# A windowed attention block with two norms: the inner norms' variance goes through DRAM, the first head's weights are loaded by themselves, and several steps change places

**Trace summary.** How to read it: one execution, slowest core, us unless ns; L and a number is a source line. 1 busy time by engine, 2 the same in 40 slices (tenths; PEclk the granted TensorE clock), 3 DMA queues, 4 the chain that set the end, 5 groups by cost and what they waited for, 6 DMA issues and landing times.

```text
span 521.9 us, 8995 instructions; the slowest of 8 cores (517.0 to 521.9 us)
## 1 busy us (share of the span) xinstructions
PE 479.8 (92%) x2872; PEld 414.5 (79%) x2872; DVE 318.6 (61%) x857; ACT 297.3 (57%) x627; POOL 289.9 (56%) x358
## 2 busy tenths in 40 slices
PE   4588899988889889999999999999999999999992
PEld 3477788877878779998888888888888888888991
DVE  7879999999899662264364437444743464242433
ACT  3489999999789674543544353435434444434441
POOL 5798888887566115553555364536453644464450
PEclk9699999999899999999999999999999999999996
DMA  8644455443224413011001101110200020001010
GB/s 185 182 112 97 111 136 134 127 126 106 68 58 104 111 36 79 1 41 41 0 25 47 41 0 49 32 41 1 66 15 23 2 62 1 0 1 40 2 41 23
DMA packets 33180, 30.85 MB, mean 59 GB/s; under 512 B 5515, under 2 KB 27403, under 8 KB 33133
## 3 DMA queue, kind: packets, MB, share of 16 engines
q1 hardware_dynamic: 33133, 30.27, 22.3%
HBM read 16.15 MB, written 6.89 MB: 44 GB/s over the span
## 4 chain that ended last, share of the span: by engine, by line
PE 72%; DVE 13%; DMA 5%; issue 4%; POOL 3%; SPq 2%; ACT 1%; DVEq 0%; POOLq 0%
PE bank L752 27%; PE bank L765 26%; DVE conv L1007 4%; PE bank L658 4%; PE bank L691 3%; DVE nscore L1049 3%; DMA room<-room 3%; PE bank L628 2%; DMA z<-in_wpt 2%; PE bank L641 2%; PE bank L723 2%; PE bank L589 1%; PE bank L615 1%; PE bank L728 1%; DVE room L1034 1%
## 5 line engine op out<-in xcount | busy, mean ns | idle before, releaser
L1296 POOL TENSOR_TENSOR room<-x_in,h_hi 128x504 fp32r<-128x504 f32 (+2 forms) x112 | 140.1, 1251 | 156.9 <-ACT x_in L932 83.7
L929 ACT ACTIVATE h_hi<-bank,vecs 128x504 fp32r<-128x504 f32 (+2 forms) x112 | 72.0, 643 | 170.8 <-PE bank L752 170.8
L765 PE MATMUL bank<-h_hi,w2h 128*128 128x504 f32 (+2 forms) x224 | 82.9, 370 | 0.1
L765 PE MATMUL bank<-room,w2h 128*128 128x504 f32 (+2 forms) x224 | 82.9, 370 | 0.0
L765 PE MATMUL bank<-h_hi,w2l 128*128 128x504 f32 (+2 forms) x224 | 82.8, 370 | 0.0
L932 ACT ACTIVATE x_in<-bank,vecs 128x504 f32<-128x504 f32 (+2 forms) x112 | 71.1, 635 | 0.0
L658 PE MATMUL bank<-vt,probt 98*98 98x98 f32 x576 | 62.5, 252 | 0.0
L878 ACT ACTIVATE prob<-nscore,nmax 98x196 f32<-98x196 f32 x144 | 57.9, 452 | 6.0 <-DVE nmax L1049 5.0
L752 PE MATMUL bank<-room,w1h 128*128 128x504 f32 x192 | 59.9, 393 | 0.0
L658 PEld LDWEIGHTS bank<-vt,probt 98*98 98x98 f32 x576 | 57.1, 168 | 0.4 <-issue 0.2
L628 PE MATMUL bank<-room 128*98 128x392 f32 x72 | 31.9, 443 | 23.4 <-DVE nmax L1049 14.3
(11 more groups left out here) (133 smaller groups left out, 903.0 us busy)
## 6 DMA issues: line engine op xcount, KB each, us to landing
x_in<-in_xa SPq DMA_DIRECT2D x12, 294.0 KB, 4.3
room<-room SPq DMA_DIRECT2D x24, 147.0 KB, 2.5
room<-room SPq DMA_DIRECT2D x36, 98.0 KB, 2.0
relu_d<-relu SPq DMA_DIRECT2D x18, 147.0 KB, 3.3
proj_in<-relu_d SPq DMA_DIRECT2D x9, 168.0 KB, 2.8
y<-in_xr SPq DMA_DIRECT2D x9, 168.0 KB, 2.9
out<-r SPq DMA_DIRECT2D x9, 168.0 KB, 2.4
y<-in_xr SPq DMA_DIRECT2D x6, 196.0 KB, 3.0
```

Source lines behind the costliest of these rows:

```text
L765: mm = pe.matmul(acc[c][:, 0:T], w[:, f, c * P:(c + 1) * P], x[:, (p * FB + f) % HRING, 0:T], start=f == 0 and n == 0, stop=f == FB - 1 an ...
L929: act.activation(h_hi[:, b % HRING, 0:T], hid[f % 2][:, 0:T], ACT.Gelu, bias=col("b1", f)).then_inc(a_g, 1)
L1296: pool.tensor_tensor(h_lo[:, b % HRING, 0:T], h_f[b % 3][:, 0:T], h_hi[:, b % HRING, 0:T].bitcast(F32), ALU.subtract).then_inc(g_hl, 1)
```

**Old kernel.**

| what | value |
|---|---|
| median of 3 runs (lowest to highest) | 521.31 us (521.27 to 521.93) |
| the profiled execution: its own time, span of its slowest core | 523.76 us, 521.9 us |
| spans of the 8 cores | 517.0 to 521.9 us |
| busy over the span: TensorE, VectorE, ScalarE, GpSimd | 479.8, 318.6, 297.3, 289.9 us |
| TensorE busy in 0 to 35 us; 35 to 165 (attention); 165 to 200 | 22.3; 114.0; 31.2 us |
| TensorE busy in 200 to 485 us (tiles); 485 to 522 | 284.88; 27.4 us |
| VectorE busy in 0 to 10, 10 to 20, 20 to 35 us | 6.80, 9.87, 10.87 us |
| granted TensorE clock, share of full speed, 35 to 500 us | 0.99 to 1.00 |
| queue's stacking DMA (98 KB), issue to landing; residual (168 KB) | 2.0 us; 2.9 us |
| GpSimd's power in the first norm; chain's first weight piece | 1.04 us; lands at 17.36 us |

**Computes.**

```python
def _layernorm_cf(x, w, b):              # over the 256 channels
    u = x.mean(1, keepdims=True)
    s = ((x - u) ** 2).mean(1, keepdims=True)
    return w * (x - u) / jnp.sqrt(s + EPS) + b

# x: (16, 256, 40, 40) float32, padded and cut into 14x14 windows (9 positions an image)
feat = chunks[0]                          # 4 heads of 64 channels, one after the other
for i in range(4):
    if i > 0: feat = feat + chunks[i]
    q, k, v = split(conv1x1(feat, Wqkv[i], bqkv[i]), [16, 32])
    q = depthwise_conv5x5(q, Wdw[i]) + bdw[i]
    attn = softmax(q^T k * SCALE + bias[i])
    feat = v attn^T
src2 = conv1x1(relu(concat(feats)), Wproj, bproj)
x = _layernorm_cf(src + src2, norm1_w, norm1_b)
h = conv1x1(gelu(conv1x1(x, Wfc1, bfc1)), Wfc2, bfc2)      # 256 -> 2048 -> 256
return _layernorm_cf(x + h, norm2_w, norm2_b)
```

**Change tried.** The inner norms (12 of 14) no longer turn their variance by matmuls. Two matmuls with the mean matrix give it on every partition; ScalarE copies one row, a DMA turns it to a column, GpSimd takes the power, a DMA stores it to DRAM and a third spreads it over all partitions. EPS is added in the sum of squares. The groups move to other blocks `f`, the projection to `f` 0 or 1; the next residual is loaded ahead of the store; the last tile's second sum lies in `y`, and its norm behind the loop. In the attention, only head 0's weights are loaded first; ScalarE issues two DMAs of turn 0; a unit is attended ahead of a turn's first scores; the first norm's spread comes a step later. VectorE's order follows.

```diff
+LN0_SPREAD = LN0 + 7            # before: its third group of matmuls at LN0 + 6
-PROJ_AT = FC2_LAG
-N2_AT, N1_AT = (5, 8, 11), (6, 9, 12)
-SQ2_AT, SQ1_AT = 7, 8
+PROJ_AT = 1, 0
+N1_AT, SQ1_AT = ((5, 8), (3, 6)), (6, 4)
+N2_AT, SQ2_AT = (4, 7), 5
...
+            def turn_variance(p, which):
+                w, T = which - 1, tokens(p)
+                await_(a_var[w], rows_before(p, which) + 1)
+                sp.dma_start(vcol[w][0:T // 4, :], rstd[w][0:1, 0:T].rearrange("o (q j) -> o q j", j=4)).then_inc(s_var[w], 16)
+            def store_rstd(p, which):
+                w, T = which - 1, tokens(p)
+                await_((g_p1, g_p2)[w], p + 1)
+                sp.dma_start(rstd_d[w, 0:T].rearrange("(q j) -> q j", j=4), rcol[w][0:T // 4, :]).then_inc(s_row[w], 16)
+            def spread_rstd(p, which):
+                w, T = which - 1, tokens(p)
+                await_(s_row[w], 16 * (rows_before(p, which) + 1))
+                sp.dma_start(rstd[w][:, 0:T], rstd_d[w:w + 1, 0:T].broadcast_to([P, T])).then_inc(s_rstd[w], 16)
...
-            sp.dma_start(wq[:, :, :].rearrange("p a b -> p (a b)"), wqkv[:, 0:QW]).then_inc(s_wq, 16)
+            sp.dma_start(wq[:, 0, :], wqkv[:, 0:QH]).then_inc(s_wq, 16)
...
+            for w, c, n in ((wq, 0, QH), (wk, QW, P), (wv, QW + HEADS * P, P)):
+                sp.dma_start(w[:, 1:HEADS, :].rearrange("p a b -> p (a b)"), wqkv[:, c + n:c + HEADS * n]).then_inc(s_heads, 16)
...
+                norms = [(c + 1, 1)] * (c + 1 < NTILES) + [(c - 1, 2)] * (1 <= c < NTILES)
+                for p, which in norms:
+                    turn_variance(p, which)
+                    store_rstd(p, which)
+                    spread_rstd(p, which)
+                if c + 2 < NTILES:
+                    await_(v_l1, steps_before(c + 1, 1, 11))
+                    residual(c + 2)
                 if c >= 1:
...
                         store_out(c - 1)
...
-                if c + 2 < NTILES:
-                    await_(v_l1, steps_before(c + 1, 1, 11))
-                    residual(c + 2)
...
-                else:
-                    for n in range(2):
-                        mm = pe.matmul(out[:, 0:T], mean_w[0:q, :], rdiag[which - 1][n][0:q, 0:T], start=n == 0, stop=n == 1)
+                if not direct(p, which):
+                    pe.matmul(out[:, 0:T], mean_w[:, :], tsum_hi[which - 1][:, 0:T], start=True, stop=False)
+                    mm = pe.matmul(out[:, 0:T], mean_w[:, :], tsum_lo[which - 1][:, 0:T], start=False, stop=True)
...
+                if s == LN0_SPREAD:
+                    stats(0, 2, 1)
+                if 0 <= s - ATTEND_LAG < UNITS:
+                    attend(s - ATTEND_LAG)
                 if 0 <= unit < UNITS and first:
                     scores(unit)
-                if 0 <= s - ATTEND_LAG < UNITS:
-                    attend(s - ATTEND_LAG)
...
+            def copy_variance(p, which):
+                w, T = which - 1, tokens(p)
+                act.wait_ge((p_l1, p_l2)[w], stats_before(p, which) + 2)
+                act.activation(rstd[w][0:1, 0:T], stats_bank(p, which)[0:1, 0:T], ACT.Copy).then_inc(a_var[w], 1)
...
-                for parts in ((3,), (4,), (5,), (6, 7), (8,), (9, 10)):
+                for parts in ((3,), (4, 5, 6)):
+                    if ln1:
+                        norm(p + 1, 1, *parts)
                     if ln2:
                         norm(p - 1, 2, *parts)
-                    if ln1:
-                        norm(p + 1, 1, *parts)
+                if p + 2 < NTILES:
+                    proj_split(p + 2, 0, 1)
                 if ln1:
-                    norm(p + 1, 1, 11, 12)
+                    norm(p + 1, 1, 8, 9, 10, 11, 12)
+                if ln2:
+                    norm(p - 1, 2, 8, 9, 10)
...
-                    if p >= 1 and f == N2_AT[1]:
+                    if p + 1 < NTILES and f == N1_AT[p > 0][1] + 2:
+                        rsqrt(p + 1, 1)
+                    if 1 <= p < NTILES and f == N2_AT[1] + 2:
                         rsqrt(p - 1, 2)
```

More of the change, by code:

```diff
@@ L103 @@
 LN0 = UNITS - 8
-LN0_PROJ, LN0_STATS, LN0_SQUARE, LN0_HALF = (LN0, LN0 + 1), (LN0 + 2, LN0 + 5, LN0 + 6), LN0 + 4, LN0 + 8
+LN0_PROJ, LN0_STATS, LN0_SPREAD, LN0_SQUARE, LN0_HALF = (LN0, LN0 + 1), (LN0 + 2, LN0 + 5), LN0 + 7, LN0 + 4, LN0 + 8
 LN0_VEC = {LN0 + 1: ("add0",), LN0 + 2: ("add1",), LN0 + 4: (3,), LN0 + 5: (4,), LN0 + 6: (5,),
            LN0 + 7: (6,), LN0 + 8: (8, 9), LN0 + 9: (10,), LN0 + 10: (11, 12)}
-PARTS_STEPS = (0, 1, 2, 7)
+PARTS_STEPS = (0, 1, 2)
 def direct(p, which):
@@ L120, in norm_steps @@
 def norm_steps(p, which):
-    return [n for n in range(13 if which == 1 else 11) if not (direct(p, which) and n in PARTS_STEPS)]
+    return [n for n in range(13 if which == 1 else 11) if n != 7 and not (direct(p, which) and n in PARTS_STEPS)]
 def steps_before(p, which, n=0):
@@ L128, in steps_before, with stats_before, rows_before @@
     return done + (0 if which == 1 else 2) + sum(1 for m in norm_steps(p, which) if m < n)
-def powers_before(p, which):
-    return sum(1 if direct(q, which) else 3 for q in range(p))
+def stats_before(p, which):
+    return sum(3 if direct(q, which) else 2 for q in range(p))
+def rows_before(p, which):
+    return sum(not direct(q, which) for q in range(p))
 FC2_LAG = 3
 HRING = FC2_LAG + 2
-PROJ_AT = FC2_LAG
-N2_AT, N1_AT = (5, 8, 11), (6, 9, 12)
-SQ2_AT, SQ1_AT = 7, 8
+PROJ_AT = 1, 0
+N1_AT, SQ1_AT = ((5, 8), (3, 6)), (6, 4)
+N2_AT, SQ2_AT = (4, 7), 5
 class Turn:
@@ L244, with build @@
 TM = max(tokens(j) for j in range(NTILES))
-def build(nc, xa, relu_d, xrs, wqkv, bias, w1t, w2t, wpt, vec, ident_in, outs):
+def build(nc, xa, relu_d, rstd_d, xrs, wqkv, bias, w1t, w2t, wpt, vec, ident_in, outs):
     ctx = ExitStack()
@@ L267, in build @@
         ident = eye[0:HALF, 0:HALF]
-        small = sb("small", [P, 12])
+        small = sb("small", [P, 8])
         mean_f = small[:, 0:1]
@@ L271, in build @@
         mean_w = sb("mean_w", [P, P], F32R)
-        ones, minus_half = small[:, 4:8], small[:, 8:12]
+        minus_half = small[:, 4:8]
         x_in = [sb(f"x_in{g}", [P, GROUP, N]) for g in range(GROUPS)]
@@ L325, in build @@
         vcol, rcol = both("vcol", [P, 4]), both("rcol", [P, 4])
-        rcol_hi, rcol_lo = both("rcol_hi", [P, 4], F32R), both("rcol_lo", [P, 4], F32R)
-        rdiag = [[sb(f"rdiag_{n}{w}", [P, TM], F32R) for n in ("hi", "lo")] for w in (1, 2)]
+        rstd = both("rstd", [P, TM])
         bank = [ctx.enter_context(nc.psum_tensor(f"bank{b}", [P, 512], F32)) for b in range(8)]
@@ L342, in build @@
         hid, acc, stat_bank = (bank[1], bank[3]), (front, qps), (bank[0], bank[2])
+        s_heads = sem("other_heads_weights_loaded")
         s_wq, s_vec, s_wk, s_wv = sem("wq_loaded"), sem("vecs_loaded"), sem("wk_loaded"), sem("wv_loaded")
@@ L371, in build @@
         g_p1, g_p2 = sem("norm1_rsqrt"), sem("norm2_rsqrt")
+        a_var, s_var, s_row, s_rstd = ([sem(f"{n}{w}") for w in (1, 2)] for n in ("variance_row", "variance_turned", "rstd_row", "rstd_spread"))
         def col(name, j=0):
@@ L390, in tap_in_psum, with last_r @@
             return padded(QROW * (k // 5) + k % 5)
+        def last_r(p):
+            return y if p == NTILES - 1 else r
         def proj_bank(p, c):
@@ L490, in block_k @@
                 await_(v_ks, t.chunks0 + CHUNKS)
-                for h in range(2):
+                for h in range(1 if t.t == 0 else 2):
                     rows = slice(64 * h, 64 * h + 64)
@@ L500, in stack_q @@
                 else:
-                    await_(s_set, 8)
+                    await_(s_set, 7)
                 for n, (row, part) in enumerate(((0, q_hi), (2, q_hi), (1, q_lo))):
+                    if t.t == 0 and n == 1:
+                        continue
                     if n != 1:
@@ L587, in q_product @@
                     pe.wait_ge(a_v, t.chunks0)
+                if t.head == 1 and t.g == 0:
+                    pe.wait_ge(s_heads, 48)
                 for p in pairs:
@@ L703, in stats @@
                 else:
-                    pe.wait_ge(steps, steps_before(p, which, (3, 5, 8)[step]))
+                    pe.wait_ge(steps, steps_before(p, which, ((3, 5, 8) if direct(p, which) else (3, 7))[step]))
                 if step == 0:
                     if p == 0 and which == 1:
-                        pe.wait_ge(s_set, 6)
+                        pe.wait_ge(s_set, 5)
                     if which == 1 and p == 1:
@@ L716, in stats @@
                         for kk in range(KT):
-                            mm = pe.matmul(out[:, 0:T], mean_w[:, :].bitcast(F32), kt3(y if which == 1 else r, T)[:, kk, :], start=kk == 0, stop=kk == KT - 1)
-                    else:
-                        pe.matmul(out[:, 0:T], mean_w[:, :], tsum_hi[which - 1][:, 0:T], start=True, stop=False)
-                        mm = pe.matmul(out[:, 0:T], mean_w[:, :], tsum_lo[which - 1][:, 0:T], start=False, stop=True)
-                elif step == 1:
```

(91 more changed lines are left out.)

21 lines of the change are left out of this document (8 added, 13 removed).

**Outcome.** The edit cost 2.1% of the run time.

The changed kernel is slower: 532.7 and 534.6 us in its undisturbed runs against 521.3 to 522.8 us of before, a ratio of 1.021 (95% interval 1.018 to 1.024). 509.0 us was predicted, with a range to 513.5.

A forecast was written before the change was run, and what follows sets the result against it. TensorE was taken to bound the kernel where most of the change acts, the tiled stage. The terms summed as 521.3 - 10.6 - 2 - 1.5 + 2 = 509.2 us; 509.0 us was predicted, range 504.5 to 513.5.

The forecast's parts named there:

- the chain of three transfers: Inner norms' round trip, about 18 us with VectorE's steps; some 25 us free from the second tile on, so no wait there.
- The size of the spread: Inner norms' transfers, the spread among them: about 2 to 2.5 us each plus issue.
- each inner norm: TensorE's queue in the tiled stage: each inner norm saves about 0.88 us, 12 of them 10.6 us.
- The first border: First, short tile: only about 15 us free for the round trip of about 18 us, so a wait of 2 us.
- the start: Before the tiles: first weight load cut to a quarter, transfers behind it move up; 2 us saved, an estimate.
- other moves: Attended unit taken ahead, moved first norm and the short last tile's wait: 1.5 us saved together.
- Taking one attended unit ahead: Attention, ahead of a head's first scores: fills part of 9.1 us spent waiting for stacked rows; within the 1.5 us.
- A wait of 2.2 us: Short last tile: TensorE's wait there, counted among the sources of the 1.5 us saving.
- The strongest way to be slower: All six tile borders: the round trip overruns by 4 us each, net 10 us more, 531 us; slower overall had chance 0.04.

**Why the prediction was wrong.**

**The main cause.** The change lost because the second norm's small turning transfer was issued 0.45 us behind the first norm's 252 KB spread in one queue. The spread took 4.0 to 6.9 us to land (medians of the cores), the turn landed behind it (GpSimd's power started 0.04 to 0.34 us after the spread's landing in 36 of 40 cases), and GpSimd, which works in order and also makes the low parts for the second products, stood still for it, up to 8.0 us. On the slowest core TensorE then waited 12.1 us in six pieces. Of the 40 such waits of GpSimd in the long tiles of the eight cores, the twelve of up to 5.17 us cost TensorE nothing, the five of 5.20 to 5.80 us cost it 0 to 0.8 us each, and the 23 of 6.11 us or more cost 1.1 to 3.0 us each. With the turn issued ahead of the spread and nothing else moved, the wait for GpSimd was gone (0 to 0.3 us on the eight cores), and the kernel took about 0.990 of the time before, where the change took 1.021 (each against the kernel of before on its own chip).

The failed step of the prediction is its judgement that the chain of three transfers, some 18 us long, fits a window of 25 us from the second tile on and so costs nothing there. The chain was priced for one norm, alone, and by its end. Two norms share the queue there, and what broke was not the end of the chain but an engine in the middle of it, which has other work behind the wait. The Trainium skill, DMA: Bandwidth & Descriptors, Queues, rings and completion order, says that a DMA engine consumes one queue's descriptors in ring order. The traces agree: issued 0.45 us behind the spread, the turn kept GpSimd waiting 7.80 us; issued 2.39 us ahead of it, 1.33 us.

**The size of the spread.** It was put at 2 to 2.5 us, near a stacking DMA of 98 KB (2.0 us), and landed in up to 9.0 us. Nearer rows stood in the view of transfers before: most loads of 256 KB of weights landed in 3.9 to 5.2 us. Reading 128 different rows of a weight tensor in place of the deviations, the same bytes landed in 2.6 to 4.2 us, and one row of that tensor read 128 times in 3.3 to 3.7 us. So neither the bytes nor the one place explain landings of 5 to 7 us. What makes the freshly stored row slow to read on most cores, and on a few not, stays open.

**The inner norms.** That each inner norm would save 0.88 us of TensorE's queue was right in mechanism and nearly in size: the eight one-column records are gone, and the matmul pair in their place costs what was said. In the five long tiles 8.8 us should have gone; the best cores of the later experiments took 237.9 us for them against 246.0, 8.1 us less. On the slowest core of the change the same stretch grew by 9.8 us: 18.6 us were lost, about 11.7 of them as waits for GpSimd. Most of the rest, about 4.7 us, are matmuls at the lower clock after a wait: 0.42 us apart and not 0.23.

**The first border.** A wait of 2 us was forecast for the first, short tile, and 3.5 to 5.4 us came, with slow matmuls behind it: the tile took 39.2 to 41.1 us against 36.4. The place was right, the size not. From the variance row's turn to the last split VectorE's steps ended 19.6 us later on the slowest core (207.76 to 227.38), the spread alone 7.5 of it; 18 us had been estimated. These are the queue's three issues and VectorE's first step behind them (start us, duration us):

```profile
207.76 0.93 SPq L469 DMA_DIRECT2D vcol<-rstd  x1
213.56 0.36 SPq L474 DMA_DIRECT2D rstd_d<-rcol  x1
215.07 0.35 SPq L479 DMA_DIRECT2D rstd<-rstd_d  x1
```

```profile
222.57 1.69 DVE L1219 TENSOR_TENSOR y<-y,rstd 128x1008 f32<-128x1008 f32 x1 [13.74 <-DMA rstd<-rstd_d]
```

Moving that norm two blocks earlier, with the turn ahead of the spread, did not help: the wait went to 1.3 us or less, and TensorE waited 2.5 to 2.9 us for the norm's first sums instead, behind the residual's load.

**The start and the tail.** 2 us were forecast for the start and 1.5 us for other moves. The first `fc1` began at 188.45 us and not 189.45 (medians of the cores), so 1.0 us came. The first weight wait changed by 1.4 us less to 0.1 us more, core by core, of 4.4 to 5.4 us before. Taking one attended unit ahead was to fill part of the wait for stacked rows. That wait fell from 5.5 to 10.0 us to 3.7 to 6.4 us, but the one for VectorE's softmax maxima rose from 13.3 to 16.9 us to 17.0 to 18.4, and both together stayed: 21.6 to 23.4 us on the cores before, 21.5 to 24.0 after. A wait of 2.2 us had been put down to an inner norm of the short last tile; it belongs to the direct norm after the loop, which the change keeps, and it was still 2.2 us.

**The strongest way to be slower** that the prediction named, an overrun at all six borders for 531 us, has about the right time, but it did not happen: the long wait stood at one border, and the rest of the loss came in mid-tile.

**What to carry to other kernels.**

Before a step moves from a fast engine to a transfer, ask which engine waits for its landing and what else that engine has in its program behind the wait; a chain that ends in time can still stall an engine in its middle. Small transfers that release an engine should be issued ahead of large ones in the same queue; here one swap turned 1.021 into about 0.990. Give every transfer of a new kind its own bounds, since a smaller transfer's 2.0 us stood here for one of 4 to 7, and count a stall of TensorE with the slow matmuls that follow it.

**What the runs showed of the hardware.**

- 252 KB spread from one row just stored to DRAM landed in 4.0 to 6.9 us in the change and in 3.7 to 7.1 us with the turn ahead of it (medians of the cores), from one row of a weight tensor in 3.3 to 3.7 us. In the change the spans of cores with equal work differed by 18 us, 512.6 to 530.9.
- A turn of 2 KB issued 0.45 us behind that spread in one queue let GpSimd start 0.04 to 0.34 us after the spread's landing in 36 of 40 cases; issued ahead of it, 2.2 to 2.7 us after the turn's own issue in 39 of 40.
- After a wait of 2.63 us TensorE's matmuls of 504 columns ran 0.42 us apart for about 2.7 us, then 0.23 again. After 5.37 us at the border they did so for about 4 us.
- GpSimd had some 5 us to spare in the long tiles: waits of up to 5.17 us cost nothing, each of 6.11 us or more did.
